# Attention by triangular solve: right sides kept in place and summed by TensorE, shifted queries summed in PSUM and copied by ScalarE

## The edit

The right sides are no longer a tile of their own: GpSimd forms them in the rows of `a_all` where the values stood. GpSimd then writes identity matrices into the diagonal 32x32 blocks of `ed` for row groups 1 to 3, so that TensorE's sum over the solved rows takes in the group's own right side as well, and what VectorE added is only copied, by ScalarE. For the queries, TensorE multiplies them by the identity into the PSUM bank where the turned maxima are then added, and ScalarE copies the bank to bf16.

```diff
--- before.py
+++ after.py
@@ -110,7 +110,7 @@
-            "rdb_ready", "xb_ready", "zb_ready", "pool_link", "rn_ready", "z_ready", "px_done", "acur", "acc_done", "rr_ready",
+            "rdb_ready", "xb_ready", "zb_ready", "pool_link", "rn_ready", "ones_set", "z_ready", "px_done", "acur", "acc_done", "rr_ready",

@@ -185,7 +185,6 @@
-        rn = sb("rn", [P, 2, 2, H, HD], at=att)

@@ -553,13 +552,20 @@
                 g.wait_ge(s[x_ld[par]], 16 * 2 * NC * (ss // 2 + 1))
                 nc.gpsimd.tensor_tensor(xb[:, par, :, :], xb[:, par, :, :], rdb[:, :].unsqueeze(1).broadcast_to([P, NB, NB]), ALU.mult).then_inc(s["xb_ready"], 1)
 
+            def own_rows_kept(ss):
+
+                wait_alone(g, "rn_ready", ss + 1, "passed_pool")
+                for c in range(1, NC):
+                    rows = slice(c * NB, (c + 1) * NB)
+                    lk(nc.gpsimd.tensor_copy(ed[rows, edn(ss, 0):edn(ss, 0) + 2, :, :, rows].rearrange("j b g e i -> j (b g e) i"),
+                                             ident[rows, rows].unsqueeze(1).broadcast_to([NB, 2 * H, NB])))
+                wait_alone(g, "pool_link", n[0], "ones_set")
+
             def right_side(ss):
                 i, pr, par = block_of(ss), ss % 2, ss % 2
-                to = rn[:, par, :, :, :]
+                to = a_all[:, 2 * pr:2 * pr + 2, i, :, 0:HD]
                 g.wait_ge(s["es_ready"], ss + 1)
-                if ss >= 2:
-                    g.wait_ge(s["px_done"], 4 * (ss - 1))
-                lk(nc.gpsimd.tensor_tensor(to, a_all[:, 2 * pr:2 * pr + 2, i, :, 0:HD], es[:, par, :, :].unsqueeze(3).broadcast_to([P, 2, H, HD]), ALU.mult))
+                lk(nc.gpsimd.tensor_tensor(to, to, es[:, par, :, :].unsqueeze(3).broadcast_to([P, 2, H, HD]), ALU.mult))
                 g.wait_ge(s["r_evac"], 2 * ss + 2)
                 nc.gpsimd.tensor_tensor(to, to, rsb[:, par, :, :, 0:HD], ALU.add).then_inc(s["rn_ready"], 1)
 
@@ -567,6 +573,7 @@
                 clear_inverse(s_)
                 scaled(s_)
                 right_side(s_)
+                own_rows_kept(s_)
 
 
         @block.scalar
@@ -657,10 +664,19 @@
                     done = nc.scalar.activation(parity(a_all[rows, 2 * pr:2 * pr + 2, i, :, 0:HD], e), parity(px[tile_of(c, e), :, :, :], e), ACT.Copy)
                     done.then_inc(s["acur"], 1)
 
+            def right_rows(ss, c):
+
+                rows = slice(c * NB, (c + 1) * NB)
+                a.wait_ge(s["acc_done"], 3 * ss + c)
+                for e in range(2):
+                    nc.scalar.activation(parity(rr[rows, :, :, :], e), parity(pacc[tile_of(c, e), :, :, :], e), ACT.Copy).then_inc(s["rr_ready"], 1)
+
             def rows_solved(g_):
                 for ss, k in groups_at[g_]:
                     if k % 2 == 0:
                         solved(ss, k // 2)
+                    else:
+                        right_rows(ss, (k + 1) // 2)
 
             def turn_attention(i):
                 nc.scalar.activation(ac.rearrange("p b (h d) -> p b h d", d=HD), a_all[:, :, i, :, 0:HD], ACT.Copy).then_inc(s["ac_ready"], 1)
@@ -703,14 +719,24 @@
                     a.wait_ge(s["su_ps"], NCH * i + c + 1)
                     nc.scalar.activation(su[:, c, :, :].rearrange("p b n -> p (b n)"), pb[0][:, (c % 2) * 512:(c % 2) * 512 + 512], ACT.Silu).then_inc(s["su_sb"], 1)
 
+            def shifted_queries(ks):
+                for k in ks:
+                    kind, s_, bb, u = jobs[k]
+                    if kind == "turn":
+                        a.wait_ge(s["mT_done"], turns_of[k] + 1)
+                        nc.scalar.activation(qm[:, s_ % 2, bb, :, :].rearrange("p g n -> p (g n)"), unit_bank(k)[:, :], ACT.Copy).then_inc(s["qm_ready"], 1)
+
+            shifted_queries(prologue)
             for g_ in range(LAST):
                 if g_ in first:
                     diagonal_weights(first.index(g_))
                 if chunk_at[g_] is not None:
                     exponents(chunk_at[g_])
+                shifted_queries(jobs_at[2 * g_])
                 sums_out(g_)
                 rows_solved(g_)
                 sums_back(g_)
+                shifted_queries(jobs_at[2 * g_ + 1])
             sums_out(LAST)
             rows_solved(LAST)
             sums_back(LAST + 1)
@@ -719,9 +745,12 @@
             gates(0, (0, 1))
             solved(STEPS - 1, 0)
             gates(0, (2, 3))
+            right_rows(STEPS - 1, 1)
             queries(0)
             solved(STEPS - 1, 1)
+            right_rows(STEPS - 1, 2)
             solved(STEPS - 1, 2)
+            right_rows(STEPS - 1, 3)
             solved(STEPS - 1, 3)
             indices_spread(0)
             exponentials(0)
@@ -833,9 +862,11 @@
                         pe.wait_ge(s["qm_ready"], turns_of[k - 2] + 1)
                 to = unit_bank(k)
                 if kind == "turn":
+                    for half in range(2):
+                        mm(to[:, half * 512:(half + 1) * 512], identb[:, :], qa[:, par, bb, 4 * half:4 * half + 4, :], start=True, stop=False, skip_group_check=True)
                     pe.wait_ge(s["mx_ready"], turns_of[k] + 1)
                     for g2 in range(G2):
-                        last = mm(to[:, g2 * P:(g2 + 1) * P], mx[:, g2, :], identb[:, :], start=True, stop=True)
+                        last = mm(to[:, g2 * P:(g2 + 1) * P], mx[:, g2, :], identb[:, :], start=False, stop=True, skip_group_check=True)
                     last.then_inc(s["mT_done"], 1)
                     return
                 if u == 0 and bb == 0:
@@ -914,6 +945,7 @@
 
             def multiply_inverse(ss, c):
 
+                i = block_of(ss)
                 rows = slice(c * NB, (c + 1) * NB)
                 if c == 0:
                     pe.wait_ge(s["z_ready"], ss + 1)
@@ -924,18 +956,20 @@
                     wait_alone(pe, "rr_ready", 2 * (3 * ss + c), "passed_pe")
                 for bb in range(2):
                     for h in range(H):
-                        right = rr[rows, bb, h, :] if c else rn[rows, ss % 2, bb, h, :]
+                        right = rr[rows, bb, h, :] if c else a_all[rows, batch(ss, bb), i, h, 0:HD]
                         last = mm(px[tile_of(c, h % 2), bb, h, :], vt[rows, bb * H + h, :], right, start=True, stop=True, skip_group_check=True)
                 last.then_inc(s["px_done"], 1)
 
             def add_known(ss, c):
 
                 i = block_of(ss)
-                done, to = slice(0, c * NB), slice(c * NB, (c + 1) * NB)
+                known, to = slice(0, (c + 1) * NB), slice(c * NB, (c + 1) * NB)
+                if c == 1:
+                    pe.wait_ge(s["ones_set"], ss + 1)
                 wait_alone(pe, "acur", 8 * ss + 2 * c, "passed_pe")
                 for bb in range(2):
                     for h in range(H):
-                        last = mm(pacc[tile_of(c, h % 2), bb, h, :], ed[done, edn(ss, bb), h // 2, h % 2, to], a_all[done, batch(ss, bb), i, h, 0:HD],
+                        last = mm(pacc[tile_of(c, h % 2), bb, h, :], ed[known, edn(ss, bb), h // 2, h % 2, to], a_all[known, batch(ss, bb), i, h, 0:HD],
                                   start=True, stop=True, skip_group_check=True)
                 last.then_inc(s["acc_done"], 1)
 
@@ -1237,10 +1271,6 @@
                 kind, s_, bb, u = jobs[k]
                 i, par = block_of(s_), s_ % 2
                 if kind == "turn":
-                    run(meanwhile)
-                    v.wait_ge(s["mT_done"], turns_of[k] + 1)
-                    V.tensor_tensor(qm[:, par, bb, :, :].rearrange("p g n -> p (g n)"), qa[:, par, bb, :, :].rearrange("p g n -> p (g n)"), unit_bank(k)[:, :],
-                                    ALU.add).then_inc(s["qm_ready"], 1)
                     return
                 g0, count, c0, w = max_units(s_)[u]
                 for _ in range(3):
@@ -1301,14 +1331,6 @@
                 if ss:
                     v.wait_ge(s["px_done"], 4 * ss)
                 V.transpose(vt[:, :, :].rearrange("p m i -> p i m"), zb[:, ss % 2, :, :].rearrange("p k i -> p i k")).then_inc(s["z_ready"], 1)
-
-            def next_rows(ss, c):
-
-                par = ss % 2
-                rows = slice(c * NB, (c + 1) * NB)
-                v.wait_ge(s["acc_done"], 3 * ss + c)
-                for e in range(2):
-                    V.tensor_tensor(parity(rr[rows, :, :, :], e), parity(pacc[tile_of(c, e), :, :, :], e), parity(rn[rows, par, :, :, :], e), ALU.add).then_inc(s["rr_ready"], 1)
 
             def attention_out(i):
                 v.wait_ge(s["y_ps"], i + 1)
@@ -1477,31 +1499,17 @@
                         turn_inverse(inv_at[g_][0])
                 for k in jobs_at[2 * g_]:
                     max_job(k, nothing)
-                for ss, k in groups_at[g_]:
-                    if k % 2:
-                        next_rows(ss, (k + 1) // 2)
                 meanwhile = some()
                 for k in jobs_at[2 * g_ + 1]:
                     max_job(k, meanwhile)
                 run(meanwhile)
```

(13 more changed lines are left out.)

## The program it belongs to

```python
def _L0_attn_ref(hidden_states, Wqkv, bqkv, Wd, bd):      # 16 heads of 8
    ...
    q, k, v = (qkv[0], qkv[1], qkv[2])                     # q, k then get rotary embedding
    ...
    logits = jnp.einsum('bhqd,bhkd->bhqk', q, k) * scale
    causal_mask = jnp.triu(jnp.full((s, s), -jnp.inf, dtype=logits.dtype), 1)
    probs = jax.nn.softmax(logits + causal_mask, axis=-1)
    L = jnp.eye(s, dtype=probs.dtype) - jnp.tril(probs, -1)
    rhs = jnp.diagonal(probs, axis1=-2, axis2=-1)[..., None] * v
    A = jax.scipy.linalg.solve_triangular(L, rhs, lower=True)
    attn_output = A.transpose(0, 2, 1, 3).reshape(b, s, HID)
    return attn_output @ Wd.T + bd
...
x = L0_attn_hidden_states                                  # (4, 1024, 128)
...
h = _layernorm(x, axis=-1) * (1 + ca) + sa
x = x + ga * _L0_attn_ref(h, L0_attn_Wqkv, L0_attn_bqkv, L0_attn_Wd, L0_attn_bd)
h = _layernorm(x, axis=-1) * (1 + cb) + sb
x = x + gb * _L0_ffn_ref(h, ...)                           # product-key experts and a gated MLP
return x
```

## The kernel as it stood

| what | before |
|---|---|
| median of 3 runs | 1971.45 us (1963.21 to 1973.41) |
| profiled execution | 1966.87 us, span 1965.1 us |
| TensorE matmul busy | 1492.7 us (76%) |
| TensorE weight load busy | 997.5 us (51%) |
| VectorE busy | 1541.4 us (78%) |
| ScalarE busy | 571.5 us (29%) |
| GpSimd busy | 85.3 us (4%) |
| chain that ended last | VectorE 46%, TensorE 40%, issue 5%, ScalarE 5% |
| 500 to 700 us: TensorE, VectorE, ScalarE busy | 151.87, 151.16, 71.75 us, granted clock 0.75 |
| TensorE matmul 64x512 bf16 (L854), mean | 425 ns |
| ScalarE 128x1024 out of PSUM (L629), mean | 1024 ns |
| ScalarE idle ahead of L629 into et | 235.5 us |
| VectorE product of the inverse (L1290), mean | 359 ns |
| ScalarE 32x128 out of PSUM (L657), mean | 278 ns |

### Its profile

How to read it: one execution, slowest core, us unless ns; L and a number is a source line. 1 busy time by engine, 2 the same in 40 slices (tenths; PEclk the granted TensorE clock), 3 DMA queues, 4 the chain that set the end, 5 groups by cost and what they waited for, 6 DMA issues and landing times.

```text
span 1965.1 us, 50053 instructions
## 1 busy us (share of the span) xinstructions
PE 1492.7 (76%) x21984; PEld 997.5 (51%) x21984; DVE 1541.4 (78%) x3723; ACT 571.5 (29%) x810; POOL 85.3 (4%) x89
## 2 busy tenths in 40 slices
PE   6665378887867768888987875678888787878876
PEld 4343255554545445544544543446556464646546
DVE  4983678888787697789788555688898989898896
ACT  2001122322433243334444452232231313232230
POOL 1000000000000000000000000000000000000000
PEclk8776666666887686677677685789898898989898
DMA  8469532220232022032021122000000000000000
GB/s 194 97 150 175 104 64 63 64 64 10 64 63 56 17 56 56 15 59 56 11 55 39 18 56 87 2 1 7 1 7 2 6 2 6 2 6 7 2 6 7
DMA packets 131421, 86.14 MB, mean 44 GB/s; under 512 B 100738, under 2 KB 118276, under 8 KB 126724
## 3 DMA queue, kind: packets, MB, share of 16 engines
q1 hardware_dynamic: 131204, 82.95, 19.3%
HBM read 31.54 MB, written 49.28 MB: 41 GB/s over the span
## 4 chain that ended last, share of the span: by engine, by line
DVE 46%; PE 40%; issue 5%; ACT 5%; POOL 1%; DMA 1%; SPq 1%; DVEq 0%; POOLq 0%; ACTq 0%
DVE mraw L1249 12%; DVE tb L1290 7%; DVE zb L1295 6%; PE pb L1013 5%; PE pb L928 4%; PE pb L908 3%; PE pb L938 3%; DVE iv L1357 3%; PE pb L1027 3%; PE pb L1038 3%; DVE sv L1350 3%; PE pb L871 2%; DVE r L1433 2%; PE pb L854 2%; DVE su L1444 2%
## 5 line engine op out<-in xcount | busy, mean ns | idle before, releaser
L1249 DVE TENSOR_REDUCE mraw<-pb 128x2 f32<-128x1024 f32 (+3 forms) x304 | 350.4, 1163 | 70.6 <-PE pb L859 53.1
L629 ACT ACTIVATE et<-pb 128x1024 f32<-128x1024 f32 x224 | 229.5, 1024 | 235.5 <-PE pb L871 234.8
L1290 DVE TENSOR_TENSOR tb<-cst,zb 128x31 f32<-128x31 f32 (+15 forms) x496 | 178.2, 359 | 71.7 <-POOL cst L554 59.2
L854 PE MATMUL pb<-kall,qa 64*128 64x512 bf16 (+3 forms) x768 | 148.5, 425 | 73.0 <-DVE mraw L1249 67.2
L908 PE MATMUL pb<-et,a_all 128*9 128x128 f32 x3584 | 179.9, 331 | 2.0 <-issue 1.1
L1295 DVE TENSOR_TENSOR zb<-zb,tb 128x31 f32<-128x31 f32 (+15 forms) x496 | 169.0, 341 | 13.4
L1027 PE MATMUL pb<-r,hoty 128*128 128x64 bf16 x3072 | 122.9, 207 | 72.3 <-DVE r L1433 58.6
L871 PE MATMUL pb<-qm,kall 64*128 64x128 bf16 x2304 | 140.6, 255 | 29.8 <-ACT et L629 13.2
L1027 PEld LDWEIGHTS pb<-r,hoty 128*128 128x128 bf16 x3072 | 117.0, 107 | 83.5 <-DVE r L1433 60.7
L1013 PE MATMUL pb<-h2T,down_s 128*128 128x512 f32 x256 | 132.0, 669 | 33.8 <-ACT su L704 33.8
L871 PEld LDWEIGHTS pb<-qm,kall 64*128 64x128 bf16 x2304 | 83.8, 109 | 93.3 <-issue 35.6
(11 more groups left out here) (190 smaller groups left out, 2178.9 us busy)
## 6 DMA issues: line engine op xcount, KB each, us to landing
ed_d<-ed SPq DMA_DIRECT2D x32, 1024.0 KB, 4.5
cst<-ed_d SPq DMA_DIRECT2D x128, 64.0 KB, 4.8
qs_d<-qkp SPq DMA_DIRECT2D x48, 128.0 KB, 2.4
ks_d<-qkp SPq DMA_DIRECT2D x48, 128.0 KB, 2.4
qa<-qs_d SPq DMA_DIRECT2D x64, 96.0 KB, 2.6
kall<-ks_d SPq DMA_DIRECT2D x8, 672.0 KB, 21.6
xin<-L_attn_hidden_states SPq DMA_DIRECT2D x4, 512.0 KB, 9.2
kall<-onesk SPq DMA_DIRECT2D x2, 1024.0 KB, 18.6
```

What stands on the lines that cost most here:

```text
L629: nc.scalar.activation(dst, src, ACT.Exp, scale=SCALE).then_inc(s["exp_done"], 1)
L854: last = mm(place, qa[64 * hh:64 * hh + HALF, par, bb, g0 + m, :], kall[64 * hh:64 * hh + HALF, batch(s_, bb), g0 + m, c0:c0 + w], start=m ...
L1249: V.reduce_max(mraw[:, bb, :, g0:g0 + count, c0 // 512], unit_bank(k)[:, :].rearrange("p (e n) -> p e n", e=2)[:, :, 0:count * w].rearrang ...
L1290: V.tensor_tensor(tb[:, 0:u, 0:w], xb[:, par, j:j + 1, u:].broadcast_to([P, u, w]), zb[:, par, 0:u, j:j + 1].broadcast_to([P, u, w]), ALU. ...
```

## On the chip

The edit saved 0.9% of the run time.

The changed kernel takes 1952.0 us (median of 13 runs, 1943.1 to 1962.8) against 1971.5 us before: the ratio is 0.991, with an interval of 0.989 to 0.993, so about 18 us of 1971 are gone by the ratio and 19 by the medians. The forecast was 1940 us, 30 us less than before. The profiled execution took 1949.32 us, span 1947.5 us.

A forecast was written before the change was run, and what follows sets the result against it. The prediction took VectorE and TensorE to set the pace in turns where the change acts. Its terms, 29 + 10 - 4 - 5 = 30 us off 1971.5 us, gave 1940 us, within 1910 to 1967.

The forecast's parts named there:

- The queries' addition off VectorE: VectorE loses 32 query additions of about 1.22 us, 39 us in all; three quarters counted on the chain, 29 us gained.
- TensorE's two added products hide: Two 512-column matmuls per turn on TensorE, 27 us in all, mostly hidden in its wait for the maxima; 4 us stay.
- The right sides off VectorE: 96 additions, 28 us, counted as nothing; of VectorE's 81 us idle ahead of them, 10 us gained.
- GpSimd's copies: Three added copies per step on GpSimd slow VectorE's products right behind its scaling by sharing; some 5 us lost.
- The way to the slow side: ScalarE's queue delays each step 2 us, TensorE's 27 us do not hide, GpSimd's copies cost 20 us: about 1995 us; slower 0.09.

## Looking back

### Why the prediction was right in direction, and its gain came out at three fifths

The main cause of the outcome: VectorE was rid of two operations, which is worth about 28 us, and the change's own GpSimd copies held VectorE up again, which costs about 10 us of that. Without the 48 copies of identity blocks the changed kernel took 1939.0 us (its sums then take in other numbers, at the same sizes); with them 1952.0; with each made twice 1962.0; before the change it was 1967 to 1971.

- **The queries' addition off VectorE, forecast 29 us less 4 for TensorE: 14 us.** This step was sized too high, and it is the term that failed most. With the queries' part alone the kernel took 1953.9 us against 1967.7 before. The forecast saw that TensorE is the next limit, but took off only a quarter for it. VectorE's busy time fell by 34.9 us and the span by 12.8: nearly two thirds became idle time, and 22.6 us of that stood ahead of the maxima, which wait for TensorE. An operation that stands on the chain in a stretch is no measure of what its removal gives there, when the other engine is 151.87 us busy in the 200 us from 500 to 700.
- **What this half rests on.** It is the move to ScalarE and not the addition in PSUM: with the copy back on VectorE, 1220 ns each, the kernel took 1969.3 us.
- **TensorE's two added products hide, forecast 4 us left of 27.** They took 23.2 us of TensorE's busy time ahead of its wait for the maxima, where the change put them, and that wait fell from 44.5 to 31.4 us in the middle stretch. Put behind the wait they made the kernel 6 us slower by the medians, so the place ahead of it is worth about that. The forecast had no term for what TensorE's older work did: it took 27.1 us less, and the granted clock was 0.794 instead of 0.778, so TensorE's busy time did not rise at all. What remains of their cost in the place that they have was not measured by itself.
- **The right sides off VectorE, forecast nothing for the operation and 10 us for the wait ahead of it: 14 us together.** Without the identity copies this part alone took 1952.8 us against 1967.4. Of the 83 us of idle time that went, 60.5 came back ahead of the maxima, so most of that wait did only move, as the low figure in the forecast supposed.
- **GpSimd's copies, forecast 5 us: about 10.** The mechanism was right (VectorE's small products for the inverse, right behind GpSimd's scaling, were seen to be long), the size was not: the rows showed products of 0.56 and 0.60 us against a mean of 0.36, and I took that excess as the measure. While a copy of 1.04 us runs, a product that needs 0.25 us takes 1.02 to 1.06. It is GpSimd's reading that does it: with the same blocks only set to zero, which GpSimd does in nearly the same time, the products were short and the kernel took 1940.2 us. The 992 products became 27.4 us longer in all; of these 7 to 15 us reach the end, by which pair of kernels is compared: 1939.0 us without the copies, or 1940.2 with blocks set to zero, against 1952.0; 1952.8 against 1967.6 where only the right sides are changed; 1952.0 against 1962.0 for each copy once and twice; and the ratios of the same pairs. The intervals of the ratios lie apart in the last two pairs and overlap slightly in the first two.
- **The way to the slow side** named ScalarE's queue, TensorE's products and GpSimd's copies. Only the last came about, and half as large as feared. Its 1995 us do not follow from its own terms: 32 + 27 + 20 us of cost, less the forecast's 29 + 10 us of gain, would give about 2011. TensorE waited 5.2 us for ScalarE's copies of the right sides, where it had waited 8.5 us for VectorE's additions in much the same stretch.

In sum 14 + 14 - 10 = 18 us, which is the measured ratio of 0.991. The forecast had 25 + 10 - 5 = 30: 11 us too much for the queries and 5 too little for the copies, against 4 too little for the right sides, so a small part of its closeness is luck. The cost of the copies could have been avoided: the identity blocks brought in by DMA, ahead of the next step's stores, gave 1938.3 us, ratio 0.9862 (0.9825 to 0.9900).

### What to carry to other kernels

When two engines set the pace in turns, count a removed operation at its full length only until the other engine is the limit; the idle time ahead of the next thing that both share says how much came back (here 22 of 35 us, and 60 of 83). Work that is handed to GpSimd "because it is idle" is not free if it reads SBUF while VectorE has operations with two SBUF inputs: look at the duration of single operations of VectorE beside it, since its busy share hides the difference. A small constant block may then come by DMA, if it is queued where nothing waits behind another step's data (here 1938.3 us, against 1956.6 where it was).

### What the runs showed of the hardware

A GpSimd copy on only 32 partitions (32x1024, 1.04 us) held up VectorE's products on all 128 (1.02 to 1.06 us instead of 0.25), while the reductions out of PSUM kept their mean of 1163 ns (1.21 us for the one beside the copies) and memsets of the same blocks held the products up hardly at all (349.0 us of products beside memsets, 374.6 beside copies, 347.2 before the change).

VectorE needs as long to turn 128x1024 of PSUM into bf16 (1220 ns) as to add a bf16 tile to it on the way (1216 ns); ScalarE's copy takes 1024 ns.

In the step shown TensorE goes through the substitution nearly all the time at the lower of its two levels, although it is busy for 15.65 of the 18 us. Windows of the kernel before (busy time of each engine, instructions; granted clock, DMA share, GB/s):

```profile
594.00:612.00 18.00, 15.65 (x406) 12.39 (x400) 8.91 (x18) 3.71 (x8) 0.00 (x0) 0.51 0.01 3
...
1246.00:1247.40 1.40, 1.40 (x67) 1.21 (x68) 0.00 (x0) 0.62 (x2) 0.00 (x0) 1.00 0.00 0
```

At 0.51, which is the lower level (1.2 GHz) nearly throughout, a block of 64 matrix instructions took 1.89 us (at 600.61 us in the chain); the one block in the second window, at the upper level (2.4 GHz), took 1.11:

```profile
1246.24 1.11 PE pb L928 x64
```

In the 8 us ahead of the first stretch, 586 to 594 us, TensorE was busy for only 3.93 us, while the chain ran over GpSimd's scaling and VectorE's products and maxima; the granted clock there was 0.62. Why it stays low in the stretch itself was not tried. The faster kernels have a higher mean granted clock over the span (0.778 before, 0.794 with the change, 0.802 with the identities by DMA), and TensorE's work is then shorter. An example before and after the change:

```profile
L854 PE MATMUL pb<-kall,qa 64*128 64x512 bf16 (+3 forms) x768 | 148.5, 425 | 73.0 <-DVE mraw L1249 67.2 <-DVE qm L1242 5.0 <-ACT ldg L596 0.4
...
L885 PE MATMUL pb<-kall,qa 64*128 64x512 bf16 (+3 forms) x768 | 142.6, 409 | 72.7 <-DVE mraw L1279 71.9 <-ACT ldg L603 0.4 <-ACT qm L727 0.2
```

Executions of one and the same kernel differ in this way too: of the six without the identity copies three took 1933 to 1935 us at 0.800 to 0.802, and two 1951 and 1955 us at 0.784 and 0.790. Whether the clock is a cause of part of the gains or only follows from shorter waits stays open.
